# A recurrence whose input VectorE writes into PSUM, with the squares of a Gaussian attention made by ScalarE

**Profiler page.** One profiled execution on the slowest core, in us unless ns is written; L12 is line 12 of the kernel. 1 busy time (PEld: TensorE's weight loads), 2 busy tenths in 40 slices (PEclk: granted clock), 3 DMA queues, 4 the chain that ended last, 5 costly groups with the idle time before them and its releaser, 6 DMA issues. The chain is left out here.

```text
span 1805.7 us, 44085 instructions; the slowest of 8 cores (1800.3 to 1805.7 us)
## 1 busy us (share of the span) xinstructions
PE 1658.0 (92%) x19114; PEld 951.8 (53%) x19114; DVE 1114.4 (62%) x2374; ACT 1029.4 (57%) x1431; POOL 548.7 (30%) x426
## 2 busy tenths in 40 slices
PE   4999999999999769999999999999686989997997
PEld 2666667666666423443334333333255434546896
DVE  4776777777776546777777767766323576723332
ACT  2455555555555438778887888888523045562332
POOL 0034433443344433444444444444231000010000
PEclk9999999999999969999999999999886578997998
DMA  7333443334321001110110110000012322100001
GB/s 199 83 63 69 94 103 68 69 67 101 77 63 25 13 24 38 47 36 13 53 36 36 39 50 13 13 19 7 6 30 49 65 54 43 20 2 2 5 4 30
DMA packets 77260, 82.39 MB, mean 46 GB/s; under 512 B 54908, under 2 KB 57724, under 8 KB 76028
## 3 DMA queue, kind: packets, MB, share of 16 engines
q1 hardware_dynamic: 77064, 79.54, 19.1%
HBM read 65.79 MB, written 13.73 MB: 44 GB/s over the span
## 5 line engine op out<-in xcount | busy, mean ns | idle before, releaser
L1301 ACT ACTIVATE b_e<-b_scores,b_k 128x1024 f32<-128x1024 f32 x256 | 270.9, 1108 | 140.1 <-PE b_scores L1225 138.8
L1225 PE MATMUL b_scores<-b_qa,b_ka 64*128 64x512 f32 x1024 | 256.2, 619 | 2.3 <-DVE b_k L1379 2.3
L1310 ACT ACTIVATE b_e<-b_e 128x2048 f32<-128x2048 f32 x128 | 244.6, 1911 | 10.9 <-issue 0.7
L1232 PE MATMUL b_attn<-b_e,b_xn 128*64 128x512 f32 x1024 | 247.9, 605 | 1.5 <-ACT b_e L1310 1.5
L1232 PEld LDWEIGHTS b_attn<-b_e,b_xn 128*64 128x64 f32 x1024 | 62.1, 136 | 171.9 <-issue 129.4
L1092 POOL TENSOR_TENSOR b_st<-b_st,b_minus_half 128x8 f32<-128x8 f32 x64 | 105.0, 1641 | 149.9 <-DVE b_st L1344 149.9
L1225 PEld LDWEIGHTS b_scores<-b_qa,b_ka 64*128 64x128 f32 x1024 | 88.6, 187 | 110.3 <-issue 100.8
L2431 DVE TENSOR_REDUCE c_top<-c_rows 128x1 f32<-128x512 f32 (+3 forms) x192 | 103.0, 555 | 62.1 <-PE c_rows L2086 38.8
L2329 ACT ACTIVATE shared<-c_keys 128x512 f32<-128x512 f32 (+3 forms) x192 | 89.8, 491 | 72.2 <-PE c_keys L2105 44.3
L263 POOL TENSOR_TENSOR a_st<-a_st,a_minus_half 128x2 f32<-128x2 f32 x32 | 22.5, 703 | 313.0 <-DVE a_st L777 238.8
L1087 POOL TENSOR_TENSOR b_sqr<-b_cen 128x512 f32<-128x512 f32 x64 | 66.5, 1039 | 111.4 <-DVE b_cen L1338 111.4
(11 more groups left out here) (373 smaller groups left out, 3589.0 us busy)
## 6 DMA issues: line engine op xcount, KB each, us to landing
a_image<-xp_dram SPq DMA_DIRECT2D x64, 289.0 KB, 8.7
a_xs<-xc_dram SPq DMA_DIRECT2D x16, 512.0 KB, 7.2
a_xr<-x_dram SPq DMA_DIRECT2D x32, 256.0 KB, 10.0
x_scratch<-a_x SPq DMA_DIRECT2D x32, 256.0 KB, 2.9
n_x2in<-x_scratch SPq DMA_DIRECT2D x32, 256.0 KB, 3.2
b_m_in<-stu_m_dram SPq DMA_DIRECT2D x16, 512.0 KB, 4.1
bounce_scratch<-c_parts SPq DMA_DIRECT2D x8, 384.0 KB, 4.5
c_qs<-bounce_scratch SPq DMA_DIRECT2D x24, 128.0 KB, 4.5
```

Of the source, the lines that this page charges most:

```text
L1225: t = pe.matmul(scores[:, kb % 2, h * HT:(h + 1) * HT], ka[rows, m % 2, kb * P:(kb + 1) * P], qa[rows, m % 2, :], start=True, stop=True)
L1232: t = pe.matmul(attn[h * C:(h + 1) * C, m % 2, :], xn[:, m % 3, token_block(kb), :], e2[:, kb % 4, h * HT:(h + 1) * HT], start=(kb == 0), ...
L1301: act.activation(e1[:, kb % 4], scores[:, kb % 2], ACT.Exp, bias=k2[:, m % 2, kb * 32:kb * 32 + 1]).then_inc(S["e1"], 1)
L1310: act.activation(e2[:, pair], e1[:, pair], ACT.Exp).then_inc(S["e2"], 2)
```

**Timings so far.**

| what | us |
|---|---|
| busy share of the span: TensorE, VectorE, ScalarE, GpSimd | 92%, 62%, 57%, 30% |
| Gaussian attention, window 645 to 1304: TensorE, VectorE, ScalarE busy, granted clock | 641.16, 443.80, 512.74, 0.98 |
| in it: copy of the projections by VectorE, 32 times, from 650.0 to 1259.1 | 1.225 each |
| in it: product of the projections by GpSimd, 32 times | 1.892 each |
| start of the recurrence, window 1304 to 1318.4: TensorE busy, granted clock | 4.75, 0.51 |
| the two sweeps, window 1318.4 to 1359.2: TensorE, ScalarE busy, granted clock | 39.94, 15.66, 1.00 |
| end of the recurrence, window 1359.2 to 1368: VectorE busy | 6.22 |
| first row scores of the causal attention, window 1391 to 1422: TensorE busy, granted clock | 25.64, 0.65 |

**Computes.**

```python
# L2_attn: Gaussian scores, then a softmax over them
Q = (x @ rot) @ Wq.T;  K = (x @ ent) @ Wk.T;  V = x @ Wv.T
dist2 = q2[:, :, None] + k2[:, None, :] - 2.0 * qk      # q2, k2: sums of squares
out = softmax(exp(-dist2)) @ V
# L2_ffn: batch norm over all samples, then a recurrence over T steps
Wx = (flat - mean) * rsqrt(var + BN_EPS) * gamma + beta
yt = sigmoid(wx_t + yt @ V.T)                           # one step
# L3_attn: causal attention (4 heads); L3_ffn: causal FFT convolution with filters
```

**Modification.** The constants of the recurrence are those that the attention loaded. Its input is no longer scaled in place and copied into PSUM by TensorE: TensorE opens each PSUM bank with a product whose values are overwritten, and VectorE writes scale times input plus offset into it, four steps at a time. Spectra go into three banks, half a spectrum to a step once the first three (`EARLY`) of eight are made ahead of the sweeps, and are taken in three batches; the top frequency of the filters is made in the steps of the recurrence from the eleventh (`FIRST_TOP`) on. States are moved while the second sweep runs, the last of them by VectorE and ScalarE. In the attention ScalarE squares the projections out of PSUM, where VectorE had copied and GpSimd squared them.

```diff
@@ attention: GpSimd, VectorE (square_qk and projected, with their calls, go) @@
-                pool.wait_ge(S["qk_ev"], m + 1)
-                pool.tensor_tensor(qk.ap(), qk.ap(), qk.ap(), ALU.mult).then_inc(S["qk_sqr"], 1)
-                dve.wait_ge(S["qk"], m + 1)
-                dve.tensor_copy(qk.ap(), work.ap()).then_inc(S["qk_ev"], 1)
@@ attention: TensorE, in project_keys and ahead of out_values (norms no longer waits for qk_sqr) @@
-                pe.wait_ge(S["qk_ev"], m + 1)
+                pe.wait_ge(S["qk_sqr"], m + 1)
@@ attention: ScalarE @@
+            def squares(m):
+                act.wait_ge(S["qk"], m + 1)
+                act.activation(qk.ap(), work.ap(), ACT.Square).then_inc(S["qk_sqr"], 1)
+            squares(0)
                 for group in range(KB // 2):
                     for kb in (2 * group, 2 * group + 1):
                         first_exp(m, kb)
+                    if group == 1 and m + 1 < ALL:
+                        squares(m + 1)
                     second_exps(m, group)
@@ recurrence: constants (v_t and gb are loaded with the filters' constants in the attention) @@
-            for dst, src in ((ident, "ident"), (v_t, "v_t"), (gb, "gb"), (w_t, "w_t")):
-                sp.dma_start(dst.ap(), d[src]).then_inc(consts, 16)
@@ recurrence: TensorE @@
+            def opened(g, k):
+                pe.matmul(z[g][k].ap().rearrange("p b c s -> p (b c s)"), ident[:, 0:C], wx[:, 0, 0:512], start=True, stop=True)\
+                    .then_inc(S[f"opened{k}"], 1)
             t.then_inc(S["moments"], 1)
+            for g in range(GROUPS):
+                opened(g, 0)
             pe.wait_ge(S["product"], 1)
...
+            def spectrum(i, half):
...
+            for g in range(GROUPS):
+                opened(g, 1)
+            for i in range(EARLY):
+                for half in range(2):
+                    spectrum(i, half)
             pe.wait_ge(S["v_scaled"], 1)
-            pe.wait_ge(S["scaled"], 1)
-            def bulk(sweep, g, quad, half):
-                pe.matmul(z[g][n % 2][:, half * HALF:(half + 1) * HALF], ident[:, half * C:(half + 1) * C], src,
-                          start=(half == 0), stop=False, skip_group_check=True)
                     for g in range(GROUPS):
+                        if s % QUAD == 0:
+                            pe.wait_ge(S[f"filled{g}"], 2 * (n // QUAD) + 2)
...
+                    if n < 2 * (NBLK - EARLY):
+                        spectrum(EARLY + n // 2, n % 2)
+                    if n == FIRST_TOP:
+                        pe.wait_ge(S["early_taken"], 1)
+                        pe.wait_ge(S["late_taken"], 2)
+                    if n >= FIRST_TOP:
+                        for _ in range(2 + n % 2):
+                            top_frequency(tops_made)
+                            tops_made += 1
@@ recurrence: ScalarE @@
+            act.wait_ge(S["spectrum"], 2 * EARLY)
+            take_spectra(act.copy, 0).then_inc(S["early_taken"], 1)
...
+            for g in range(GROUPS):
+                act.wait_ge(S[f"y{g}"], 2 * STEPS)
+                for j in range(HALF):
+                    act.copy(*into(1, j, g, STEPS - QUAD, STEPS)).then_inc(S["act_states"], 1)
+            act.wait_ge(S["top"], 1)
+            act.copy(w.filt_top.ap(), tops.ap().rearrange("p e i -> p i e"))
@@ recurrence: VectorE @@
-            dve.tensor_scalar(wx, wx, st[:, 10:11], st[:, 11:12], ALU.mult, ALU.add).then_inc(S["scaled"], 1)
+            def fill(quad):
+                for g in range(GROUPS):
+                    if quad < 2:
+                        dve.wait_ge(S[f"opened{quad}"], GROUPS)
+                    else:
+                        dve.wait_ge(S[f"y{g}"], (quad - 1) * QUAD)
...
+                        dve.tensor_scalar(z[g][quad % 2][:, half * HALF:(half + 1) * HALF], src, st[rows, 10:11], st[rows, 11:12], ALU.mult, ALU.add)\
+                            .then_inc(S[f"filled{g}"], 1)
+            take_states((0, 1), 0, STEPS - 2 * QUAD)
+            take_states((0, 1), STEPS - 2 * QUAD, STEPS - QUAD)
...
+            t = take_states((0,), STEPS - QUAD, STEPS)
@@ causal attention: TensorE, in the first row scores @@
-                    if n < C // 2:
-                        top_frequency(2 * n)
-                        top_frequency(2 * n + 1)
```

More of the change, by code:

```diff
@@ L934, in __init__ @@
         self.x2in = sb("x2in", [P, self.SLOTS, NT, C])
+        self.v_t = sb("v_t", [P, P])
+        self.gb = sb("gb", [P, 2])
         self.u = sb("u", [P, OWN, NT, C])
@@ L1023, in gauss_attention_phase @@
         S = {n: sem(n) for n in """set_up half fused fused_ev turned turned_ev keys_w w_ready cen0 cen1 sqr0 sqr1 sum0 sum1 rstd0 rstd1 xn0 xn1
-            xn_t xt_ev qk qk_ev qk_sqr g ka_ev aux_mm rows s e1 e2 av ot o_t om t3_ready gram gram_ev xn3_t xt3_ev wx wx_ev
+            xn_t xt_ev qk qk_sqr g ka_ev aux_mm rows s e1 e2 av ot o_t om t3_ready gram gram_ev xn3_t xt3_ev wx wx_ev
             quarter root gate_top gate_exp mixed""".split()}
@@ L1027, in gauss_attention_phase @@
                         (w.basis, "stu_basis"), (w.phis[:, :, 0:SPECTRAL], "stu_phi"), (w.phis[:, :, 2 * SPECTRAL:ROWS_F], "stu_taps"),
-                        (w.dft.ap(), "stu_dft"))
+                        (w.dft.ap(), "stu_dft"), (gauss.v_t.ap(), "v_t"), (gauss.gb.ap(), "gb"))
         FILTER_CONSTS = 16 * len(filter_loads)
@@ L1113, in _ @@
                 rstd(0, m)
-                if m == 0:
-                    square_qk(0)
             for m in range(ALL):
-                last, start = m == ALL - 1, m + 2 < ALL
+                start = m + 2 < ALL
                 if m == 4:
                     root()
-                if not last:
-                    square_qk(m + 1)
                 if start:
@@ L1177, in norms @@
             def norms(m):
-                pe.wait_ge(S["qk_sqr"], m + 1)
                 pe.wait_ge(S["ka_ev"], m + 1)
@@ L1278, in _ @@
                         if not last:
-                            pe.wait_ge(S["qk_ev"], m + 2)
+                            pe.wait_ge(S["qk_sqr"], m + 2)
                         out_values(m - 1)
@@ L1363, in transposed @@
                 dve.tensor_copy(qa[:, m % 2], work[:, 0, :]).then_inc(S["xt_ev"], 1)
-            def projected(m):
-                dve.wait_ge(S["qk"], m + 1)
-                dve.tensor_copy(qk.ap(), work.ap()).then_inc(S["qk_ev"], 1)
             def keys(m):
@@ L1483, in _ @@
             transposed(0)
-            projected(0)
             keys(0)
@@ L1496, in _ @@
                     take_output(m - 1)
-                if not last:
-                    projected(m + 1)
                 if start:
@@ L1575, in own_tokens, with recurrence_phase @@
     return d[name][bass.ds(2 * j + half, 1)].rearrange("o (n p) c -> (o p) n c", p=P)
-def recurrence_phase(nc, d, wx, gram, states, w, causal):
+def recurrence_phase(nc, d, wx, gram, states, w, causal, gauss):
     HALF = OWN // 2
@@ L1592, in recurrence_phase @@
     QUAD = 512 // (COLS // GROUPS)
+    QUADS = 2 * STEPS // QUAD
     SEQ = 512 // OWN
     TOLERANCE = 2.0 ** -20
+    BATCHES = ((0, 3), (3, 6), (6, NBLK))
+    EARLY = BATCHES[0][1]
+    PITCH = 144
     with ExitStack() as ctx:
@@ L1607, in recurrence_phase @@
         spare = [ctx.enter_context(nc.psum_tensor(f"r_spare{k}", [P, 512], F32)) for k in range(2)]
+        tops = ctx.enter_context(nc.psum_tensor("r_tops", [C, C, NBLK], F32))
         z_seq = [spare[k][0:C].rearrange("p (b s) -> p b s", b=OWN) for k in range(2)]
[L1609 to L1612, removed]
+        ident, v_t, gb, w_t = gauss.ident, gauss.v_t, gauss.gb, gauss.w_t
         moment = sb("moment", [C, C])
@@ L1618, in recurrence_phase @@
         y = [[sb(f"y{w}{g}", [C, STEPS, OWN, GCH]) for g in range(GROUPS)] for w in range(2)]
-        y_start = [sb(f"y_start{g}", [C, OWN, GCH]) for g in range(GROUPS)]
-        y_again = [sb(f"y_again{g}", [C, OWN, GCH]) for g in range(GROUPS)]
+        y_start = sb("y_start", [C, OWN, GCH])
+        ends = sb("ends", [C, OWN, CHUNKS + 1])
         gap = sb("gap", [C, GROUPS, OWN, GCH])
@@ L1624, in recurrence_phase, with place, ended, into @@
         y_seq = [sb(f"y_seq{k}", [C, SEQ, OWN]) for k in range(2)]
-        consts, dve_chain = sem("consts"), sem("dve_chain")
-        S = {n: sem(n) for n in """half ones row_sum moments product squares v_scaled var rstd scaled start again z0 z1 y0 y1 judged counted verdict copied
-            z_seq y_seq seq_copied spectrum taken filled""".split()}
+        dve_chain = sem("dve_chain")
+        S = {n: sem(n) for n in """half ones row_sum moments product squares v_scaled var rstd scaled start opened0 opened1 filled0 filled1 z0 z1 y0 y1
+            judged counted verdict act_states z_seq y_seq seq_copied spectrum early_taken late_taken top cleared""".split()}
         next_loaded = sem("next_loaded")
         NEXT = 16 * (len(causal.loads) + 2)
-        CONSTS = 16 * 4
         block = ctx.enter_context(nc.Block())
```

(147 more changed lines are left out.)

1 line of the change is left out of this document (removed).

**Forecast.** TensorE was taken to set the attention's pace (zero gain); start -4, sweeps -10, states about -3 and row scores -13 us sum to -30, of which 27 us were kept: 1783 us, range 1773 to 1797 us.

**Effect.** The edit saved 0.84% of the run time.

The time fell to 0.9916 of the time before, 95% interval 0.9893 to 0.9940: about 15 us of 1810 us, to some 1795 us. Ratios and times here are of executions outside a slower state, which some executions of every kernel fall into and in which the cores of one die or both show a lower granted clock. In the profiled execution two cores came 18 us late to the attention (the slowest span, 1805.4 us, is one of them), so stages are compared as medians of the eight cores and rows are shown of core 0, whose span fell from 1800.3 to 1783.4 us.

What follows compares the result with a forecast made beforehand.

Steps and rivals of the forecast that it cites:

- Row scores: First row scores of the causal attention: 32 rounds lose top products, VectorE's reduction becomes the limit; about 0.42 us each, -13 us.
- Start of the recurrence: Before the first step: constants save about 3.4 us, scaling and copies 5.6 us, added work costs some 5 us; about -4 us.
- Attention: Gaussian attention: TensorE sets the pace and ScalarE's 1.62 us idle time covers its new pass of about 1.1 us; zero.
- The danger I named: Attention: squares late in ScalarE's order delay `out_values` 1.2 us in 31 samples, 37 us, about 1820 us; slower given 0.03.
- Sweeps: Recurrence steps: 0.95 us each, 32 times, from 1.28 us a step in sweeps of 40.8 us; -10 us.
- a lower clock in the thinner sweeps: Recurrence sweeps: a lower clock, with small waits in the attention, is why 27 us were kept of the 30 us sum.
- End: End of the recurrence: of the 3.75 us of states about 3 us go.

**Why the prediction was right in direction and too large in size.**

The prediction was 1783 us, within 1773 to 1797 us: 27 us less than before. The measured ratio of 0.9916 is some 15 us less (about 1795 us). That lies within the range, 2 us from its slow end, but two terms were wrong, and it is the width of the range that covers them.

**Main cause of the measured outcome.** The top frequency of the filters left the first row scores of the causal attention: 42.90 us became 30.00 us, and with it alone put back, 43.10 us. Made in the recurrence's steps instead, it costs 5.45 us there (the sweeps take 34.30 us without it and 39.75 us with it), so the move is worth some 7.6 us in these two stretches; in the time of the whole kernel that is not clear of the noise (0.9939 of the time before with it put back, 0.9916 with the whole change, intervals overlapping). The start of the recurrence adds a gain of 4.15 us; what left the sweeps, the copies by TensorE and the three spectra made ahead of them (not separated), adds 6.1 us (40.40 to 34.30 us with the top frequency out), which the top products use up but for 0.65 us.

**Row scores: right.** I said that 32 rounds lose 0.42 us each, 13 us, with VectorE's reduction as the next limit. Measured 12.9 us, and TensorE now waits for the reduction.

**Start of the recurrence: right in sum.** I counted 4 us and 4.15 us came. Of the 3.4 us that the constants saved, 3.2 us went to the opening products, which stand on TensorE ahead of the product that the statistics wait for; the gain comes from the scaling of all inputs and TensorE's copies, which the first step no longer waits for: it comes 2.5 us after the statistics in place of 5.9 us.

**Attention: right.** I counted zero, since TensorE sets the pace and ScalarE was idle for 1.62 us. The stage took 654.15 and 654.05 us; the squares take 1.02 us in that gap. The danger I named, that `out_values` waits 1.2 us for them in each sample, did not come: in the sample read they end 0.4 us before it starts.

**Sweeps: the step that failed.** I estimated 0.95 us for each of 32 steps, 10 us less, from bare steps of 0.79 us at the end of the second sweep. The sweeps took 39.75 us in place of 30.4 us. The ten steps with half spectra took 1.24 us each, 2.9 us over the estimate together. The steps with top products took about 0.8 us as long as the granted clock was 1.00 and 1.38 us once it was 0.50, which it was for the last 15 or so: 6.5 us over the estimate. Against the same steps at the full clock it is 15 times 0.6 us, some 9 us (an estimate). The bare steps of the kernel before stood behind copies of 256 columns and ran at clock 1.00 to the end; without the copies the clock fell in mid-sweep, and with a product of the copies' shape added to each step from the eleventh on it stayed. I had named a lower clock in the thinner sweeps and kept only 3 us for it and for waits in the attention together. That the clock sets the pace, and not VectorE's writes into PSUM, the steps show: at clock 1.00 one takes 0.79 us while such a write runs, and at 0.50 one takes 1.39 us with no write left to come. The added products agree: with 256 columns more a step the clock stays at 1.00 and the sweeps take 43.60 us; with 128 columns against a wider stationary part it falls, the same step goes from 1.34 to 2.30 us, and the sweeps take 58.90 us. What in the work made the clock fall or stay is open. The Trainium skill (TensorE: Matmul & The Clock Gate, section "What's actually happening") says that a gate sets the clock by how busy the engine has been, with two levels, 1.2 and 2.4 GHz. In the sweeps the trace agrees on the two levels: stretches stand at 0.50 or 1.00, and only those that hold a change lie between. On how busy the engine was, page and measurement differ: by the profile, whose ends of products are modelled, TensorE was busy for all of 21 us at 0.50, and the measurement decides.

**End: the other step that failed.** I took the 3.75 us of copies of the states for the path and counted 3 us. They ran beside the conditional branch: from the verdict to the next phase it took 5.45 us with the copies behind the verdict and 5.43 us with them moved, and with all copies put back the stretch grew by only 0.75 us. Without the branch it fell by 3.95 us. The row behind the copies said so: after them VectorE still waited 1.77 us for TensorE's sequencer. What in the branch costs that time, the value loads, the jump or the loading of the instructions behind it (five instruction transfers in the 5.43 us, one in the 1.42 us without the branch), was not separated. The Trainium skill (Advanced Engine Details and Errata, section "Control Flow Timing") gives a compare-and-branch as about 108 ns; by that figure, an estimate, the compare would be a small part of the 3.95 us measured.

**What to carry to other kernels.**

A duration taken from a stretch is one at that stretch's clock: where a change takes wide products from TensorE and leaves a thin alternation with ScalarE, price its products at 1.2 GHz too (here 1.38 instead of 0.79 us a step). Small products moved into such gaps were free here only while the clock was up: at 0.50 two or three of them cost 0.35 us a step. And before counting work behind a verdict or a branch as path, look at what the engine waits for after that work: here it hid 3 of 3.75 us.

**What the runs showed of the hardware.**

The busy share of TensorE, as the profile models it, did not tell its clock: 21.00 of 21.00 us stood at 0.50 after the change, 30.50 of 30.50 us at 1.00 with the large added product. A small product added to each later step made the second half of the sweeps slower than one of twice the columns, since the clock fell with the one and not with the other (2.30 against 1.44 us a step; at clock 1.00 it was 1.34 against 1.44 us). The conditional branch on three engines, its value loads included, cost 3.95 us although its block never ran.
